# A four-layer graph network: where the opening loads are issued, and how the last layer prepares its chunks and fetches its C rows

**Profile.** How to read it: one execution, slowest core, us unless ns; L and a number is a source line. 1 busy time by engine, 2 the same in 40 slices (tenths; PEclk the granted TensorE clock), 3 DMA queues, 4 the chain that set the end, 5 groups by cost and what they waited for, 6 DMA issues and landing times. The chain is left out here.

```text
span 1007.9 us, 11132 instructions
## 1 busy us (share of the span) xinstructions
PE 862.6 (86%) x3835; PEld 553.8 (55%) x3835; DVE 707.2 (70%) x1024; ACT 503.7 (50%) x775; POOL 231.2 (23%) x127
## 2 busy tenths in 40 slices
PE   2899990899999999999699899979798898986855
PEld 2665530788888888864355579934333343432322
DVE  2477756999999999517821448671667777788797
ACT  1554402777777777635210146504385276367352
POOL 5000000000000000000000010000867765766983
PEclk7999995999999999999799859999899989999899
DMA  7379768012210221059100000001112111211210
GB/s 258 139 279 334 250 239 347 7 78 84 83 52 31 83 83 42 0 218 421 54 1 0 1 1 1 1 22 54 73 43 85 42 52 44 83 52 44 84 52 11
DMA packets 34906, 96.46 MB, mean 96 GB/s; under 512 B 5216, under 2 KB 10218, under 8 KB 27946
## 3 DMA queue, kind: packets, MB, share of 16 engines
q1 hardware_dynamic: 29728, 94.69, 25.4%
q10 hardware_dynamic: 5136, 1.26, 0.6%
HBM read 77.94 MB, written 18.01 MB: 95 GB/s over the span
## 5 line engine op out<-in xcount | busy, mean ns | idle before, releaser
L197 PE MATMUL PS<-ident,big 128*128 128x128 f32 x1123 | 160.0, 283 | 59.5 <-DVE big L1662 28.8
L1490 PE MATMUL PS<-big 128*128 128x256 f32 x768 | 193.9, 384 | 4.3 <-ACT big L1338 4.0
L197 PEld LDWEIGHTS PS<-ident,big 128*128 128x128 f32 x1123 | 138.6, 147 | 86.5 <-issue 44.2
L340 POOL TENSOR_TENSOR big<-big 128x1024 f32<-128x1024 f32 x64 | 148.9, 2350 | 0.3
L1490 PEld LDWEIGHTS PS<-big 128*128 128x128 f32 x768 | 133.4, 190 | 22.5 <-ACT big L1338 7.6
L1107 DVE TENSOR_TENSOR_SCAN big<-PS,stripes,big 128x512 f32<-128x512 f32 x96 | 118.2, 1268 | 35.0 <-ACT PS L537 25.1
L834 PE MATMUL PS<-big,ident 128*128 128x512 f32 x256 | 130.7, 636 | 11.5 <-POOL big L350 11.5
L1338 ACT ACTIVATE big<-PS 128x512 f32<-128x512 f32 x192 | 104.7, 599 | 59.0 <-PE PS L197 58.3
L1662 DVE SCALAR_TENSOR_TENSOR big<-big,rz 128x2048 f32<-128x2048 f32 x48 | 112.7, 2350 | 0.9
L309 POOL MEMSET big<- 128x16 f32 x1 | 0.1, 130 | 492.2 <-DVE big L929 492.2
L1640 DVE CUSTOM_DVE_ANT_0 big<-big 128x2048 f32<-128x2048 bf16 x48 | 109.7, 2289 | 0.1
(11 more groups left out here) (188 smaller groups left out, 991.5 us busy)
## 6 DMA issues: line engine op xcount, KB each, us to landing
big<-in_adj SPq DMA_DIRECT2D x16, 2048.0 KB, 8.3
at_dram<-big SPq DMA_DIRECT2D x4, 4096.0 KB, 18.9
big<-at_dram SPq DMA_DIRECT2D x4, 4096.0 KB, 27.1
big<-b_dram SPq DMA_DIRECT2D x16, 1024.0 KB, 4.8
big<-e_dram SPq DMA_DIRECT2D x6, 1024.0 KB, 13.8
out_x<-big SPq DMA_DIRECT2D x4, 256.0 KB, 2.3
big<-in_L_gnn_conv_w SPq DMA_DIRECT2D x1, 512.0 KB, 4.3
wt<-in_L_gnn_w_in SPq DMA_DIRECT2D x1, 256.0 KB
```

Source lines behind the costliest of these rows:

```text
L197: return nc.tensor.transpose(PS[:, bank, col:col + P], src, ident[:])
L340: nc.gpsimd.tensor_tensor(dbu[k % 3], du[c % 2], bb[group % 2][:, k % 4, :].unsqueeze(1).to_broadcast([P, DI, CH]), ALU.mult).then_inc(dbu ...
L1490: m = nc.tensor.matmul(PS[:, 4 + k // 3, 0:256], hw[:, jt, h, :], qt[v % 4][:, 256 * c:256 * c + 256], start=(h == 0 and jt == 0), stop=(h ...
```

**Starting point.**

- median of 3 runs: 1009.7 us (1009.58 to 1011.84)
- the profiled execution: its own time, its span: 1010.04 us, 1007.9 us
- busy over the span: PE, DVE, ACT, POOL: 862.6, 707.2, 503.7, 231.2 us
- 10 to 20 us: PE, DVE, ACT busy: 0.94, 4.50, 0.21 us of 10
- 885 to 945 us: PE, DVE, ACT, POOL busy: 46.26, 47.59, 39.62, 41.98 us of 60
- 945 to 1002 us (last chunk): PE, DVE, ACT, POOL busy: 40.10, 52.17, 21.23, 42.02 us of 57
- one scan, one DVE product with C: 1.27 us, 1.20 us
- one POOL product: 2.35 us
- load of four B rows to all partitions, issue to landing: 4.8 us

**Computes.**

```python
# N = 2048 nodes, 128 features; adj is 2048 x 2048 f32
x = _layernorm(x + _L0_gnn_ref(x, adj, adj, ...))   # 3 attention heads and two GRU cells
x = _layernorm(x + _L1_gnn_ref(x, adj, ...))        # mean over neighbours, linear
x = _layernorm(x + _L2_gnn_ref(x, adj, ...))        # attention over all nodes
x = _layernorm(x + _L3_gnn_ref(x, adj, ...))        # graph convolution, then Mamba
# layer 0 begins with the diagonal taken off adj:
dn = jnp.diag(node_adj)
node_adj_norm = node_adj.at[idx, idx].add(-dn)
# layer 3:
h = jax.nn.relu(adj @ x @ gcn_w + gcn_b)
h = (h - mu) * lax.rsqrt(var + EPS) * ln_g + ln_b
xc, z = split(h @ w_in)
u = silu(conv4(xc) + conv_b)
dbc = u @ w_xp                                      # 8 columns for dt, 16 B, 16 C
dt = softplus(dbc[:, :8] @ w_dt + b_dt)
dA, dBu = exp(dt * A), dt * B * u                   # 256 channels, 16 states
hst = dA_t * hst + dBu_t                            # a scan over the 2048 nodes
y = (hst @ C_t + u * D_skip) * silu(z)
return y @ w_out
```

**Change tried.** Opening: ACT loads the table of its functions first and issues only the head and attention weights; the GRU and linear weights are issued by SP behind the first two loads of adj. DVE takes the diagonal out of tile k+1 before it copies the transposed tile k.

Last layer: the rows of C go to DRAM with those of B, and for POOL's steps SP loads each row from there, spread over the partitions, into one of four buffers; PE's spread and ACT's copy of these steps go away. In chunk 0 SP waits for the adjacency product of chunk 1 (`a_mm` 2) before the first B load, since the four buffers lie where that product reads. POOL's products get two buffers and are added up a step later. The graph convolution of chunk c+2 is made during chunk c (that of chunk 1 ahead of the steps), and the pieces of the preparation lie at other steps. The relu stays in PSUM, and the first rescale reads it there.

```diff
-        b_dram = nc.dram_tensor("b_dram", (NCH, STATES, CH), F32, kind="Internal").ap()
+        b_dram = nc.dram_tensor("b_dram", (NCH, 2 * STATES, CH), F32, kind="Internal").ap()
...
-        ahg, cc = XT[:, 0:CH], XT[:, CH:2 * CH]
-        hcp = XT[:, 2 * CH:4 * CH].rearrange("p (b t) -> p b t", b=DI)
+        ahg = XT[:, 0:CH]
+        hcp = [XT[:, 2 * CH:4 * CH].rearrange("p (b t) -> p b t", b=DI), strip(1, 14, 2)]
+        cc = [strip(1, 10 + r)[:, 0, :] for r in range(4)]
...
+        def sums_at(k):
+
+            return [i for i in (k - 2, k - 1) if 0 <= i < STEPS and on_pool(i) == (i == k - 2)]
+
+        sum_order = [i for k in range(STEPS + 2) for i in sums_at(k)]
+
+        def sums_with(k):
+
+            return sum_order.index(k) + 1
...
-                sp.dma_start(b_dram[c], dbc[0:STATES, :]).then_inc(b_out, 16)
+                sp.dma_start(b_dram[c], dbc[0:2 * STATES, :]).then_inc(b_out, 16)
                 sp.wait_ge(b_out, 16 * (c + 1))
+                if c == 0:
+                    sp.wait_ge(a_mm, 2)
                 for r in range(4):
                     group = 4 * c + r
                     if group >= 2:
                         sp.wait_ge(dbu_ready, 4 * group - 4)
                     sp.dma_start(bb[group % 2], b_dram[c, 4 * r:4 * r + 4, :].partition_broadcast(P)).then_inc(b_in[group % 2], 16)
+                    for k in range(4 * group, 4 * group + 4):
+                        if on_pool(k):
+                            p, row = pool_before(k), STATES + k % STATES
+                            if p >= 4:
+                                sp.wait_ge(hcp_ready, p - 3)
+                            sp.dma_start(cc[p % 4], b_dram[c, row].partition_broadcast(P)).then_inc(c_in[p % 4], 16)
...
+                p = pool_before(k)
                 pool.wait_ge(scan_done, 2 * (k + 1))
-                pool.wait_ge(cc_ready, pool_before(k + 1))
-                if pool_before(k):
-                    before = max(i for i in range(k) if on_pool(i))
-                    pool.wait_ge(y_mm, before + 1)
-                nc.gpsimd.tensor_tensor(hcp, cc.unsqueeze(1).to_broadcast([P, DI, CH]), hs[k % 3],
+                pool.wait_ge(c_in[p % 4], 16 * (p // 4 + 1))
+                if p >= 2:
+                    earlier = [i for i in range(k) if on_pool(i)][p - 2]
+                    pool.wait_ge(y_mm, sums_with(earlier))
+                nc.gpsimd.tensor_tensor(hcp[p % 2], cc[p % 4].unsqueeze(1).to_broadcast([P, DI, CH]), hs[k % 3],
...
-                nc.scalar.activation(ahg, PS[:, bank, :], ACT.Relu).then_inc(g_ev, 1)
+                nc.scalar.activation(PS[:, bank, :], PS[:, bank, :], ACT.Relu).then_inc(g_ev, 1)
...
-            def c_copy(k):
-
-                act.wait_ge(c_mm, k + 1)
-                act.wait_ge(hcp_ready, pool_before(k))
-                act_copy(cc, PS[:, 4, :]).then_inc(cc_ready, 1)
...
+            for j in range(3):
+                decay(j)
+            relu(1, 1)
+
+            def next_chunk(c, n):
 
                 if n == 0:
-                    relu(c, 0)
-                elif n == 1:
                     inverse_root(h_var, c + 1, 4 * c, 4, h_log, h_root)
                 elif n == 2:
-                    ht_copy(c, 0)
-                elif n == 5:
-                    u_out(c, 0, 0)
-                elif n == 6:
-                    u_out(c, 1, 1)
+                    ht_copy(c, 1)
+                elif n == 4 or n == 6:
+                    u_out(c, n // 2 - 2, 0)
+                    exp_and_log()
                 elif n == 7:
-                    for b in range(DI):
-                        z_out(c, b, b)
-                    exp_and_log()
-                elif n == 8:
                     dbc_copy(c, 0)
                     piece(c, 0, 0)
-                elif n == 9:
-                    dt_abs(c, 0, 1)
-                    piece(c, 1, 0)
-                    dt_log(c, 0)
-                elif n == 10:
-                    piece(c, 2, 0)
-                elif n == 11:
-                    dt_abs(c, 1, 0)
-                    dt_log(c, 1)
-                elif n == 15 and c + 1 < NCH:
-                    a_copy(c + 1, 1)
-
-            for j in range(3):
-                decay(j)
+                elif n == 8 or n == 9:
+                    piece(c, n - 7, 0)
+                elif n == 10 or n == 12:
+                    dt_abs(c, n // 2 - 5, 0)
+                    dt_log(c, n // 2 - 5)
+                elif n >= 14:
+                    z_out(c, n - 14, 0)
+                    exp_and_log()
+
+            def chunk_after(c, n):
+
+                if n == 14:
+                    a_copy(c, 1)
+                elif n == 15:
+                    relu(c, 1)
...
-                if on_pool(k):
-                    c_copy(k)
                 if c < NCH - 1:
                     save_state(k)
-                    prepare(c + 1, n)
-                if c and n == 2:
+                if c < NCH - 2:
+                    chunk_after(c + 2, n)
+                if c < NCH - 1:
+                    next_chunk(c + 1, n)
+                if c and n == 4:
                     inverse_root(o_var, c, 4 * (c - 1), 4, o_log, o_root)
             for half in range(2):
                 inverse_root(o_var, NCH + half, 4 * (NCH - 1) + 2 * half, 2, o_log, o_root)
...
+                c, d = k // STATES, dve_before(k)
                 if k % STATES == 0:
                     pe.wait_ge(piece_ev, 3 * (c + 1))
-                if k:
-                    if on_pool(k - 1):
-                        pe.wait_ge(cc_ready, pool_before(k))
-                    else:
-                        pe.wait_ge(hcd_ready, dve_before(k))
+                if d:
+                    pe.wait_ge(hcd_ready, d)
                 nc.tensor.matmul(PS[:, 4, :], sel[:, k % STATES, :], pieces[c % 2][0:96, :], start=True,
...
+            gcn(1, 1)
...
+            def next_chunk(c, n):
+
+                if n == 1:
+                    h_fill(c, 1)
                 elif n == 2:
+                    pe.wait_ge(zg_ready, 2 * c)
+                    conv_part(c, 0, 0, range(0, 1))
                 elif n == 3:
+                    conv_part(c, 0, 0, range(1, 4))
                 elif n == 4:
+                    pe.wait_ge(u_ready, 2 * c + 1)
+                    conv_part(c, 1, 0, range(0, 2))
                 elif n == 5:
+                    conv_part(c, 1, 0, range(2, 4))
                 elif n == 6:
+                    dbc_product(c, 0)
+                elif n == 7 or n == 8:
+                    take_off(c, n - 7, 0)
+                elif n == 9:
+                    pe.wait_ge(piece_ev, 3 * (c + 1))
+                    dt_product(c, 0, 0)
+                elif n == 11:
+                    pe.wait_ge(dt_ready, 2 * c + 1)
+                    dt_product(c, 1, 0)
+                elif n == 13:
+                    pe.wait_ge(dt_ready, 2 * c + 2)
                     z_product(c, 0, 0)
+                elif n == 14:
                     pe.wait_ge(zg_ready, 2 * c + 1)
+                    z_product(c, 1, 0)
+
+            cuts = {4: (0, 1), 7: (1, 3), 8: (3, 5), 9: (5, 7), 10: (7, 9), 11: (9, 11), 12: (11, 14), 13: (14, 16)}
+
+            def chunk_after(c, n):
+
+                if n == 4:
+                    if c >= 3:
+                        pe.wait_ge(o_added, c - 2)
+                    pe.wait_ge(ht_ev, c)
+                if n in cuts:
+                    a_part(c, 1, *cuts[n])
+                elif n == 14:
+                    gcn(c, 1)
 
             for k in range(STEPS):
                 c, n = k // STATES, k % STATES
+                if not on_pool(k):
+                    spread(k)
+                for i in sums_at(k):
+                    add_up(i)
+                if c and n == 2:
                     pe.wait_ge(yg_ready, c)
                     if c < NCH - 1:
+                        pe.wait_ge(ht_ev, c + 2)
                     out_product(c - 1, 1, range(4), o_mm)
+                if c < NCH - 1:
+                    next_chunk(c + 1, n)
+                if c < NCH - 2:
+                    chunk_after(c + 2, n)
...
+            h_spread(1, 1)
             for k in range(STEPS):
                 c, n = k // STATES, k % STATES
                 if k + 1 < STEPS:
                     scan(k + 1)
                 if not on_pool(k):
                     weigh(k)
+                if c and n == 0:
...
+                        h_rescale(c + 1, 1)
...
+                if c < NCH - 2 and n == 15:
+                    h_spread(c + 2, 1)
...
+            for k, name in enumerate(["edge_Wih", "edge_Whh", "node_Wih", "node_Whh"]):
+                sp.dma_start(raw[:, 3 * k:3 * k + 3, :],
+                             t["L0_gnn_" + name].rearrange("(g p) k -> p g k", p=P)).then_inc(raw_in, 16)
+            sp.dma_start(raw[:, 12, :], t["L1_gnn_neigh_W"]).then_inc(raw_in, 16)
+            sp.dma_start(raw[:, 13:15, :], t["L1_gnn_lin_W"].rearrange("o (b c) -> o b c", c=P)).then_inc(raw_in, 16)
```

(117 more changed lines are left out.)

7 lines of the change are left out of this document (removed).

**Effect.** Run time went down by 3.0%.

The changed kernel takes 981.57 us (median of 4 runs, 973.41 to 984.07) against 1009.64 us before (1008.98 to 1011.84) on the same chip. The ratio is 0.9704, with a 95% interval of 0.9644 to 0.9764. The profiled execution took 980.19 us, its span is 978.4 us.

What follows compares the result with a forecast made beforehand. The prediction took in-order handovers, with no engine at its limit alone, to bound the last layer, and PE's wait for ACT the opening: 1009.7 - 7 (opening) - 23 (chunks) + 6 (late start) = 986 us, range 972 to 1000.

Steps and rivals of the forecast that it cites:

- The opening: Layer 0: with most loads on SP, transposes of adj begin near 16 us and this carries through, 7 us off.
- The late first scan: Last layer: B load waits for chunk 1's adjacency product, then POOL; first scan at about 718 instead of 712.23, 6 us on.
- The chunks: Last layer, first three chunks: POOL's steps leave the handovers, 23 spreads leave PE; 7 to 8, 7 to 8, 8 us off.
- the ring: Last layer's in-order handovers: PE's spread of C waits for DVE, ACT's copy for PE, POOL for ACT; change removes POOL's steps.
- PE's work as the bound of the first two chunks: Last layer: after the change PE's work holds the first two chunks at about 73 us, 7 to 8 us off each.
- The last chunk: End of the last layer: DVE is busy 52.17 of 57 us, so the change gives nothing there.
- The way to a slower kernel: Handovers only move, steps gain nothing, late start stays, opening's gain lost to loads queued behind adj: 1015 us, chance 0.06 slower.

**Why the prediction was right in its sum, and where its steps were wrong.**

The forecast was 986 us, 972 to 1000; the change measured 981.57 us against 1009.64. The main cause is in two parts. In layer 0 the stage that reads adj ends 14.8 us earlier, mostly because DVE takes the diagonal out one tile ahead; 14.5 us of it reach the last layer. In the last layer the first three chunks take 23.8 us less, mainly because ACT stands less in front of its decays waiting for PE, both for the C rows and for the products of the preparation: from the first scan on, ACT's waits for PE fell from 84.7 to 41.1 us, and the waits of the scans for decays from 35.7 to 10.2 us. A smaller part is DVE's own work: of the 23.8 us, 15.7 are less idle time of DVE and 8.1 less busy time, and its rescales there took 13.7 us before and 6.3 after, as fewer of the slow ones run beside POOL's products. A late first scan gives back 6.4 us and the last chunk 2.4 us: -14.5 + 6.4 - 23.8 + 2.4 = -29.5 us, the difference of the spans.

That the sum came out 4.4 us off is in part luck. The reason given for the opening would have brought 3 to 4.4 us and not 7, the larger gain there had not been foreseen, and the reason given for the chunks gives nothing by itself.

- **The opening, 7 us forecast, 14.5 measured.** The forecast said that the transposes of adj would begin near 16 us instead of 23.45, and that this carries through. Both halves of that were wrong. They began at 19.05 us, since they stand in PE's order behind small matmuls that wait for an attention vector to land at 17.3 us. With the loads moved alone they began 5.4 us earlier, but only 3.0 us of it reached the end of the stage, and the kernel took 1006.26 us instead of 1011.65. And the larger gain was left out: six times PE waited for DVE's subtraction of the diagonal, 8.2 us in all, and a tile with such a wait took 5.92 us instead of 4.32. With the diagonal taken ahead alone, the kernel took 1001.8 us, and that stage ended 10.6 us earlier. The forecast took a PE that is nearly always busy there (113.9 of 122.1 us) to mean that only the start could be gained; the 8.2 us that were left were these waits, and PE's work itself became 2.2 us shorter, at a granted clock of 1.00 in place of 0.97.
- **The late first scan, 6 us forecast, 6.4 measured.** The forecast had the first B load wait for the adjacency product of chunk 1, and the first scan for POOL, and so it was. With that load issued ahead of the wait the first scan came at 697.46 instead of 704.17 us and the kernel took 971.35 us. The steps behind it were as long (273.2 and 274.2 us), so nothing there takes the loss back.
- **The chunks, 7 to 8, 7 to 8 and 8 us forecast, 6.7, 8.3 and 8.8 measured.** The sizes were right, and the reason given for them was only half of it. The forecast laid the gain on the C rows of POOL's steps leaving the ring in which PE's spread of C waits for DVE, ACT's copy for PE and POOL's product for ACT. That alone gives nothing: with C by DMA, POOL's products added up a step later and the old preparation and opening the kernel took 1030.42 us, nearly 2% more than before, and with every product added up in the next step again 1019.72 us, with 297.3 us from the first scan on against 295.7 before. The new preparation alone gives hardly more: with the C rows put back on PE and ACT the changed kernel took 998.26 us, with 292.5 us from the first scan on. Together they took 274.2 us there, 21.5 us less than before (270.0 us with every product added up in the next step, as in the two kernels with 297.3 and 292.5).

  The step that failed is that removing one of ACT's waits would bring its own share. ACT works in order, and its decays stand behind both kinds of waits. With C by DMA alone ACT's waits for PE fell from 84.7 to 65.1 us, but the scans waited for decays as long as before (36.6 and 35.7 us). With the new preparation alone the scans waited only 20.4 us for decays, but 46.3 us of ACT's 53.9 us of waits for PE were for the copy of C, and DVE waited 14.7 us for ACT before rescales and before finishing dt, where it had not waited before. In the old preparation ACT mostly took a product in the same step in which PE made it; in the new one it takes it a step later (dbc, the product that gives dt, B and C, is made in step 6 and copied in step 7).

  Beside this there is a path that the forecast did not have: DVE's rescales are slow beside POOL's products. They took 16.0 us before from the first scan on, 22.6 us with C by DMA alone, 17.4 us with the new preparation alone and 10.7 us with both; so with C by DMA alone 6.6 us more went into them. The slow rescale of h was in ACT's way too: one of 4.15 us held up PE's transpose in the kernel before, and ACT waited 6.97 us for that.
- **PE's work as the bound of the first two chunks, 73 us forecast for each.** They took 74.4 and 71.6 us, but PE is busy for 62.9 and 65.6 us of that. The first is therefore not held by PE's work (11.5 us idle), and the second is only close to it (6.0 us idle); here too the number was nearer than the reason. The third has 54.0 of 64.4 us of PE and 56.3 of DVE, and still some 8 us of waits of DVE.
- **The last chunk, no change forecast, 2.4 us measured.** It went from 61.4 to 63.8 us up to the end of the span. A rescale beside POOL took 3.16 us instead of 1.11 (2.0 us), and DVE waited 2.41 us for the last spread of C; the granted clock was 0.87 in this stretch and 0.99 before. What each did to the end was not taken apart.
- **The way to a slower kernel** was that the new order only moves the handovers and the steps gain nothing: 1015 us. With the whole change this did not come. With C by DMA alone the steps did gain nothing (1030.42 us and 1019.72 us, with the old opening).

Not settled: the new preparation was moved only as a whole, so that the step's distance between PE and ACT, the earlier graph convolution and the relu left in PSUM are not told apart. That the step's distance does it is read from ACT's waits and was not tried alone, nor was a kernel in which only the rescales keep clear of POOL. The granted clock differs between these kernels from the first scan on, 0.88 with C by DMA alone and later sums and 0.91 to 0.95 in the others, and what it did to each was not taken apart; the same last layer took 295.4 us at 0.95 and 299.4 us at 0.93. The runs of the changed kernel spread over 10.7 us (the two longest, 982.95 and 984.07 us, at 0.931 and 0.934, the shortest, 973.41 us, at 0.942), those of the kernel with the early B load over 2.2 us; why is open.

The Trainium skill, "DMA: Bandwidth & Descriptors", section "Issuing engines are not separate DMA queues", says that issuing from several engines saves only the sequencer's time to issue. The traces agree: with most loads issued by SP, ACT's first copy moved from 21.08 to 7.97 us, while DVE's work on the first tile of adj, which waits for its load, began at 13.26 us before and at 13.21 us after.

**What to carry to other kernels.**

When an engine runs in order and one of its jobs paces the others, list everything that stands ahead of that job and waits for another engine; taking one such wait away brings little while the next one stands there, and changes that test as useless alone can be worth 20 us together. Placing a consumer's part a step behind the producer's is what the new preparation does (it was not tried alone); if sums are put off, look at what the doubled step now delays. When waits go and the time stays, look at the busy time too: here DVE's rescales grew from 16.0 to 22.6 us when POOL ran beside more of them. In a stage that is 93% busy, add up the short waits before calling it full: here taking the diagonal a tile ahead, which removed waits of up to 1.6 us, gave 10.6 us, and starting the transposes 5.4 us earlier gave 3.0 us.

**What the runs showed of the hardware that was not expected.**

Four rescales of DVE on 128x128 tiles (tensor_scalar) took 1.10 us in all while POOL was idle, and 4.15 us while POOL's products ran; in the other kernels such a group beside POOL took 2.0 to 4.7 us. The timeline of the kernel before:

```profile
798.66 6.96 POOL L340 TENSOR_TENSOR big<-big 128x1024 f32<-128x1024 f32 x3
...
802.07 4.15 DVE L1072 TENSOR_SCALAR big<-big,mv,rstd 128x128 f32<-128x128 f32 x4
...
811.64 1.10 DVE L1072 TENSOR_SCALAR big<-big,mv,rstd 128x128 f32<-128x128 f32 x4
```

In the changed kernel the rescale of h reads PSUM, and it takes 1.37 us both beside POOL and, ahead of the steps (at 670.40 us), with POOL idle:

```profile
779.94 2.35 POOL L360 TENSOR_TENSOR big<-big 128x1024 f32<-128x1024 f32 x1
779.96 1.37 DVE L1092 TENSOR_SCALAR big<-PS,mv,rstd 128x128 f32<-128x128 f32 x4 [0.16 <-DVE big L1173]
```

The Trainium skill, "SBUF — State Buffer", section "SBUF: two separate sides", says that DVE in a two-port mode and GpSimd take a shared pair of ports as an exclusive lock, and that the one that comes second blocks for the whole instruction of the other. The traces agree: four rescales took 3 us more, about one product of POOL (2.35 us) and part of another, and those that read PSUM took no longer beside POOL than without it.

PE's sums took 5.29 us for eight matmuls in one place of the kernel with C by DMA alone and later sums, and 3.60 us for eight in the changed kernel (at 801.88 us). The granted clock from the first scan on was 0.88 of full in that kernel, against 0.95 in the kernel before and 0.93 in the changed one; what it did to the 1030.42 us was not taken apart.
